# First MLP block moved into the last two steps of the mixer, in one program with it

**Trace summary.** One profiled execution on the slowest core, in us unless ns is written; L12 is line 12 of the kernel. 1 busy time (PEld: TensorE's weight loads), 2 busy tenths in 40 slices (PEclk: granted clock), 3 DMA queues, 4 the chain that ended last, 5 costly groups with the idle time before them and its releaser, 6 DMA issues. The chain is left out here.

```text
span 1801.9 us, 26342 instructions
## 1 busy us (share of the span) xinstructions
PE 1656.9 (92%) x8965; PEld 1390.1 (77%) x8965; DVE 1079.8 (60%) x2298; ACT 803.7 (45%) x1723; POOL 607.2 (34%) x792
## 2 busy tenths in 40 slices
PE   5999995999999999999999999988989989899884
PEld 4898984788888888877887888767877778778773
DVE  7788854543556554675334234457776777777772
ACT  4676662322323322121222222237777777776860
POOL 5455543111111111432111112374354344344422
PEclk9899996999999999999999999989999999999996
DMA  3000001100101101231011111200000000000000
GB/s 125 30 25 13 1 1 42 57 24 20 30 27 40 34 25 38 80 109 62 15 33 37 27 37 48 80 24 13 1 13 1 13 7 7 13 1 13 13 7 19
DMA packets 32968, 54.27 MB, mean 30 GB/s; under 512 B 3840, under 2 KB 9120, under 8 KB 32832
## 3 DMA queue, kind: packets, MB, share of 16 engines
q1 hardware_dynamic: 32832, 52.55, 9.5%
HBM read 43.10 MB, written 9.44 MB: 29 GB/s over the span
## 5 line engine op out<-in xcount | busy, mean ns | idle before, releaser
L1190 POOL TENSOR_TENSOR m_a_lo<-m_prod,m_a_hi 128x512 fp32r<-128x512 f32 x100 | 134.5, 1345 | 636.2 <-ACT m_a_hi L1264 636.1
L1260 ACT ACTIVATE m_prod<-t_ps 128x512 f32<-128x512 f32 x100 | 59.9, 599 | 539.4 <-PE t_ps L112 539.4
L1414 DVE TENSOR_TENSOR m_prod<-m_prod,t_ps 128x512 f32<-128x512 f32 x100 | 68.8, 688 | 381.9 <-ACT m_prod L1260 381.8
L1951 ACT ACTIVATE t_p<-t_ps,t_nmax 128x128 f32<-128x128 f32 (+1 forms) x512 | 181.7, 426 | 71.2 <-DVE t_nmax L2048 70.5
L2048 DVE TENSOR_REDUCE t_nmax<-t_ps 128x2 f32<-128x512 f32 (+1 forms) x192 | 132.0, 688 | 74.9 <-PE t_ps L2129 41.0
L2054 DVE TENSOR_TENSOR t_pT_lo<-t_ps,t_pT_hi 128x512 fp32r<-128x512 f32 x192 | 131.3, 684 | 38.5 <-ACT t_pT_hi L1944 37.8
L1944 ACT ACTIVATE t_pT_hi<-t_ps 128x512 fp32r<-128x512 f32 x192 | 116.8, 608 | 53.6 <-PE t_ps L2138 53.1
L110 PE MATMUL t_ps<-m_hT_hi,m_w_hi 128*128 128x512 f32 x312 | 121.5, 389 | 0.7 <-DVE f_w_lo L1306 0.7
L112 PE MATMUL t_ps<-m_hT_hi,m_w_lo 128*128 128x512 f32 x312 | 121.5, 389 | 0.0
L111 PE MATMUL t_ps<-m_hT_lo,m_w_hi 128*128 128x512 f32 x312 | 121.4, 389 | 0.0
L2138 PE MATMUL t_ps<-consts,t_p 128*128 128x128 f32 x768 | 115.7, 273 | 0.0
(11 more groups left out here) (287 smaller groups left out, 4710.1 us busy)
## 6 DMA issues: line engine op xcount, KB each, us to landing
m_raw<-in_w_mlp SPq DMA_DIRECT2D x75, 256.0 KB, 2.7
a_xt<-in_x SPq DMA_DIRECT2D x8, 512.0 KB, 3.6
t_yl<-in_x SPq DMA_DIRECT2D x16, 256.0 KB, 4.1
x_store<-stream SPq DMA_DIRECT2D x4, 1024.0 KB, 5.3
t_yl<-x_store SPq DMA_DIRECT2D x16, 256.0 KB, 2.7
out<-t_yl SPq DMA_DIRECT2D x16, 256.0 KB, 2.0
m_raw<-in_w_attn SPq DMA_DIRECT2D x10, 256.0 KB, 2.7
a_att<-in_w_mixer SPq DMA_DIRECT2D x8, 256.0 KB, 2.8
```

What stands on the lines that cost most here:

```text
L1190: pool.tensor_tensor(a_lo[:, n % 2, :], prod[:, :], f(a_hi[:, n % 2, :]), ALU.subtract).then_inc(lo, 1)
L1414: dve.tensor_tensor(prod[:, :], prod[:, :], ps[:, U + TURN_AT["unit", n, 0] % 2, :], ALU.mult).then_inc(prodd, 1)
L1951: last = act.activation(p[:, u % 2, h * width:(h + 1) * width], ps[:, S + u % 2, h * width:(h + 1) * width], ACT.Exp, bias=nmax[:, u % 3, ...
```

**Starting point.**

| | us |
|---|---|
| median of 3 runs | 1799.0 (1798.86 to 1800.97) |
| the profiled execution, its own time | 1803.77 |
| its span in the trace | 1801.9 |
| TensorE busy (share of the span) | 1656.9 (92%) |
| VectorE busy | 1079.8 (60%) |
| ScalarE busy | 803.7 (45%) |
| GpSimd busy | 607.2 (34%) |

**Task.**

```
# x: 8 batches of 256 tokens, 512 wide; rms = x * rsqrt(mean(x*x) + 1e-5) * w
h = x + mamba2(rms(x, ln1))                       # mixer: chunks of 128, 4 heads
x1 = h + (silu(rms(h, ln2) @ gate.T) * (rms(h, ln2) @ up.T)) @ down.T     # 1792 hidden
x2 = x1-normed LoRA MLP (hidden 1376, rank 16), residual
x3 = attention (32 heads, 8 of keys and values, rope), residual
out = linear with weights unpacked from bit planes (4 or 8 bits, chosen by norm) + bias
```

**Patch.** Mixer, MLPs and attention become one program, and the barrier between them is gone. In step 6 of the mixer the engines also take the statistics and the feed of block 0 and the first three weight pieces; in step 7, the last, the next pieces, the statistics of block 1, and gate and up of units 0 and 1 for block 0 (unit 1's up stands behind the mixer's last output product) with unit 0's silu, product and split. The feed of block 1 moves from unit 0's turn to the turns of units 1 and 2. Weights are taken in the order of FIRST_PIECES. The PSUM banks of the mixer are renumbered, and all buffers of the later stages are laid by hand over mixer buffers that have become free. Several signals are merged into fewer semaphores. The number of matmuls stays. The diff is shown without changes of indentation.

```
@@ -132,12 +158,8 @@
 MISC_BEFORE, MISC_BANK = misc_turns()
 
 
-def mixer(nc, d, consts, stream, hT):
-
-
+def mixer(nc, d, consts, stream, hT, m, ps):
     NW, RAW = 14, 4
-    with ExitStack() as ctx:
-    m = Memory(nc, ctx)
     w_hi = m.sb("a_w_hi", [P, NW, 512], F32R)
     w_lo = m.sb("a_w_lo", [P, NW, 512], F32R)
     vecs = m.sb("a_vecs", [P, VEC_COLS])
...
@@ -185,8 +207,7 @@
     y = m.sb("a_y", [P, 2, HEADS, P])
     y_hi = m.sb("a_y_hi", [P, 2, HEADS, P], F32R)
     y_lo = m.sb("a_y_lo", [P, 2, HEADS, P], F32R)
-    ps = m.banks("a_ps")
-    RING, SC, CSB, YB, SMALL, MISC = 0, 2, 3, 4, 5, 6
+    RING, SMALL, CSB, YB, SC, MISC = (0, 2), 1, 3, 4, 5, 6
     dt_ps, cs_ps = ps[:, SMALL, 0:2 * HEADS], ps[:, SMALL, 2 * HEADS:4 * HEADS]
     dtT_ps = ps[0:HEADS, SMALL, SEQ:2 * SEQ]
...
@@ -360,10 +379,11 @@
                 c_low(f_, 2)
             if there(b):
                 y_low(b, 0)
+                if b == BATCH - 1:
+                    unit_low(0)
                 y_low(b, 1)
 
-    @block.scalar
-    def _(act):
+    def scalar_program(act, piece, feed, silu_of, high_of):
         def weight_high(n):
             if n < 10:
                 act.wait_ge(w_scaled, n + 1)
...
@@ -497,6 +517,9 @@
                 cs_out(f_)
             if there(b):
                 state_high(b)
+            if b == BATCH - 1:
+                piece(3)
+                piece(4)
             if there(f_):
                 silu_pair(f_, 0)
                 tapped(f_, 2)
...
@@ -518,7 +541,17 @@
                 silu_z(f_, 3)
             if there(b):
                 y_high(b, 0)
+            if b == BATCH - 2:
+                piece(0)
+                piece(1)
+            if b == BATCH - 1:
+                silu_of(0)
+                high_of(0)
+                piece(5)
+            if there(b):
                 y_high(b, 1)
+            if b == BATCH - 2:
+                piece(2)
             if there(f_):
                 silu_z(f_, 4)
                 kx_high_(f_)
@@ -527,11 +560,13 @@
                     weight_high(n)
             if there(f_):
                 exponential(f_, 0)
+            if b == BATCH - 2:
+                feed(0, 0)
+                feed(0, 1)
             if there(g):
                 softplus(g)
 
-    @block.vector
-    def _(dve):
+    def vector_program(dve, feed_stats, tokens, piece, feed, product_of):
         def weight_low(n):
             dve.wait_ge(w_high, n + 1)
             dve.tensor_tensor(w_lo[:, n, :], wide(raw(n)), f(w_hi[:, n, :]), ALU.subtract).then_inc(w_low, 1)
...
@@ -679,6 +714,8 @@
                 weight_low(3)
             if there(b) and there(e):
                 statistics(e)
+            if b == BATCH - 2:
+                feed_stats(0)
             if there(f_):
                 convolve(f_, 0)
             if b == -1:
@@ -712,8 +749,22 @@
                 normalise(e)
             if there(g):
                 softplus_in(g)
+            if b == BATCH - 2:
+                tokens(0, 0)
+            if b == BATCH - 1:
+                piece(3)
+                piece(4)
+                feed_stats(1)
+                product_of(0)
             if there(b):
                 gate(b, 1)
+            if b == BATCH - 2:
+                piece(0)
+                piece(1)
+                piece(2)
+            if b == BATCH - 1:
+                piece(5)
+                piece(6)
             if there(e):
                 normalise_again(e)
             if b == -1:
@@ -722,6 +773,9 @@
             if there(f_):
                 kx_split(f_)
                 exponents(f_, 0)
+            if b == BATCH - 2:
+                tokens(0, 1)
+                feed(0, 0)
             if there(b):
                 residual(b, 0)
             if there(g):
@@ -731,9 +785,10 @@
                 side_of(f_, 0)
             if there(b):
                 residual(b, 1)
+            if b == BATCH - 2:
+                feed(0, 1)
 
-    @block.tensor
-    def _(pe):
+    def tensor_program(pe, feed, fed, gate, up):
         def misc_free(what, b):
 
             use = MISC_BEFORE[what, b]
...
@@ -873,6 +928,8 @@
                 project(f_, 0)
                 cumulate(f_)
                 project(f_, 1)
+            if b == BATCH - 1:
+                fed(0)
             if there(b):
                 decays(b, 1)
                 scores(b, 1)
@@ -882,8 +939,13 @@
                 state(b)
             if there(f_):
                 project(f_, 2)
+            if b == BATCH - 1:
+                gate(0, 0, 0)
             if there(b):
                 values(b, 0)
+            if b == BATCH - 1:
+                up(0, 0, 0)
+                gate(0, 0, 1)
             if there(g):
                 h_turned(g)
             if there(f_):
@@ -899,9 +961,24 @@
                 kx_turned(f_)
                 decays(f_, 0)
                 scores(f_, 0)
+            if b == BATCH - 2:
+                pe.wait_ge(z_done, 2 * BATCH)
+                pe.wait_ge(csv_done, BATCH)
+                feed(0, 0)
             if there(b):
                 output(b, 0)
+            if b == BATCH - 2:
+                pe.wait_ge(lsub, 4 * (2 * b + 3))
+                feed(0, 1)
+            if there(b):
                 output(b, 1)
+            if b == BATCH - 1:
+                pe.wait_ge(lsub, 8 * BATCH)
+                pe.wait_ge(ecs_done, BATCH)
+                up(0, 0, 1)
+
+    signals = {"h_tp": h_tp, "silu": silu, "proj": proj, "sc": sc, "res": res, "out_mm": out_mm}
+    return Programs(sync_program, gpsimd_program, scalar_program, vector_program, tensor_program, signals)
 
 
 UNIT = 3 * 512
...
@@ -940,6 +1017,15 @@
         (("lut", 1),), (("attn", 7),), (("lut", 2),), (("attn", 8), ("attn", 9)), (("lut", 3),))
 
 
+
+FIRST_PIECES = ((0, 0), (0, 1), (1, 0), (0, 2), (1, 1), (1, 2), (2, 0), (2, 1), (2, 2))
+HIGH_EARLY, LOW_EARLY = 6, 7
+
+FEED_SPOTS = {(0, 0, 1): (1, 0), (0, 0, 2): (1, 1)} | {(g, i, j): (b, j) for (g, i), b in FEEDS_AT.items() if (g, i) != (0, 0)
+                                                       for j in range(2)}
+FEED_AHEAD = (0, 0, 2)
+
+
 def weight_pieces():
...
@@ -1122,9 +1199,11 @@
                 sp.wait_ge(stored, 16 * e)
             sp.dma_start(x1_out[:, e * TPB:(e + 1) * TPB, :], stream[:, e * TPB:(e + 1) * TPB, :]).then_inc(stored, 16)
 
+        sp.wait_ge(mix["h_tp"], 2 * BATCH)
         sp.dma_start(ln2[:, :], d["ln2"]).then_inc(ln_in, 16)
         for q in PIECES_AT[None]:
             load_piece(q)
+        sp.wait_ge(mix["sc"], 2 * BATCH)
         sp.dma_start(planes, d["planes"][:, 0:TREE_BITS, :]).then_inc(tree_in, 16)
         sp.dma_start(powers, d["bits"][:, 1, :]).then_inc(tree_in, 16)
         sp.dma_start(entries, d["luts"][:, :, 0:16]).then_inc(tree_in, 16)
...
-            n = unit_at(g, i, j)
+        def unit_low(n):
             pool.wait_ge(hi, n + 1)
             if n >= 2:
                 pool.wait_ge(down, n - 1)
             pool.tensor_tensor(a_lo[:, n % 2, :], prod[:, :], f(a_hi[:, n % 2, :]), ALU.subtract).then_inc(lo, 1)
+
+        mixer_program(pool, feed_roots, unit_low)
+        feed_roots(1)
+        for g, i, j in spots():
+            n = unit_at(g, i, j)
+            if n:
+                unit_low(n)
             if (g, i) in ENDS_AT:
                 if j == 0:
                     end_roots(ENDS_AT[g, i])
...
@@ -1226,6 +1309,10 @@
                 to, g = weight(q, True)
                 if g >= 2:
                     act.wait_ge(down, units_to(g - 1))
+                elif g == 1:
+                    act.wait_ge(mix["out_mm"], 2 * BATCH)
+                else:
+                    act.wait_ge(mix["proj"], PAIRS * (BATCH - 1) + (3 * u + part) // 2 + 1)
                 act.activation(to, raw[:, q % RAW, :], ACT.Copy).then_inc(w_high, 1)
 
         def feed_high(b, half):
...
-            piece_high(q)
-        for g, i, j in spots():
-            n = unit_at(g, i, j)
+        def unit_silu(n):
             act.wait_ge(gate_up, n + 1)
             if n:
                 act.wait_ge(lo, n)
             act.activation(prod[:, :], ps[:, G + TURN_AT["unit", n, 0] % 2, :], ACT.Silu).then_inc(silu, 1)
+
+        def unit_high(n):
             act.wait_ge(prodd, n + 1)
             if n >= 2:
                 act.wait_ge(down, n - 1)
             act.activation(a_hi[:, n % 2, :], prod[:, :], ACT.Copy).then_inc(hi, 1)
-            if (g, i) in FEEDS_AT and j < 2:
-                feed_high(FEEDS_AT[g, i], j)
+
+        mixer_program(act, piece_high, feed_high, unit_silu, unit_high)
+        for q in PIECES_AT[None][HIGH_EARLY:]:
+            piece_high(q)
+        for g, i, j in spots():
+            n = unit_at(g, i, j)
+            if (g, i, j) == FEED_AHEAD:
+                feed_high(*FEED_SPOTS[g, i, j])
+            if n:
+                unit_silu(n)
+                unit_high(n)
+            if (g, i, j) in FEED_SPOTS and (g, i, j) != FEED_AHEAD:
+                feed_high(*FEED_SPOTS[g, i, j])
```

(243 more changed lines are left out.)

2254 lines of the change are left out of this document (1062 added, 1192 removed).

**After the run.** New time over old: 0.9879, so faster.

The changed kernel takes 1778.15 us (median of 4 runs, 1776.11 to 1781.89) against 1799.99 us for the kernel before, measured beside it: a ratio of 0.9879, with a 95% interval of 0.9867 to 0.989, or 21.8 us less. The profiled execution has a span of 1780.1 us.

A forecast was written before the change was run, and what follows sets the result against it. TensorE was taken to set the pace on both sides of the seam. There 23.5 us idle plus about 9 us missing clock gave 32.5 us, less 4.5 returning: 1799 - 28 = 1771 us, 8 times in 10 between 1764 and 1780.

The forecast's parts named there:

- What the seam could give: Between mixer and first MLP block: 23.5 us idle TensorE plus about 9 us of missing clock, 28 of 32.5 us won.
- What comes back at the seam: In the last mixer steps and first MLP block: 4.5 us return through a TensorE wait, added queued work and a residual.
- The other two that were named: VectorE and ScalarE work queued ahead of last splits; last residual before first down product; within the 4.5 us, unpriced singly.
- That nothing else would change: Whole kernel: no matmul added or removed, so the seam's 32.5 us is all the change can win.
- The barrier: Between the programs at the seam: the change takes it away; no size of its own was given.
- The other side: Last two mixer steps: shared memory and queued pieces hold TensorE, clock falls, 1804 us; slower by over 0.2% chance 0.04.

**Why the prediction held, and where a step of it did not.**

The main cause of the outcome is the refilled seam between the mixer and the first MLP block. From the key split of the last mixer batch to the fifth turn of an MLP unit the kernel takes 68.43 us where it took 94.94, 26.5 us less, as TensorE no longer stands there for short chains of the other engines. The kernel was forecast at 1771 us, between 1764 and 1780; it takes 1778.15. That it stayed inside is partly luck: no term named the 7.0 us that the MLPs lose, and none the 4.1 us that the mixer wins, without which it would have taken 1782 us.

- **What the seam could give.** The prediction read 23.5 us of idle TensorE and some 9 us of half clock between 270 and 330 us of the kernel before, and took 28 of those 32.5 us as won. The 9 us are a little low: busy time times missing clock, stretch by stretch, is 10.3 us by its own rows, and half of the 19.5 us that the trace has TensorE busy at the lower level is 9.8 us, so there were 33.2 us to win. The traces say 26.5 us were won. The mechanism was right in both halves: with gate and up of the first two units put back behind the mixer the kernel took 1788.29 us, and TensorE stood 5.33 us for the last attention split again. With the statistics, feed and weight pieces put back too, it took 1804.74 us and TensorE stood 6.31 us for the first normalised tokens.
- **What comes back at the seam.** The forecast wait of some 2 us at the head of the last step, until VectorE has split block 0, was 1.98 us in the trace. The other two that were named, for the last attention splits and for the residual of the last batch, do not show. TensorE's other waits there are 0.49 us for a split of the mixer's output and 0.96 us for the tokens of block 1, 3.4 us in all. What was missed is what follows the first: the granted clock is 0.66 from 270 to 280, matmuls start 0.43 us apart, and the records of the clock hold the lower level for 6.8 us, which is 3.4 us lost. So 6.8 us came back instead of 4.5, which closes the sum: 33.2 less the 26.5 won is 6.7. Behind the same wait of 1.98 us in the changed kernel with its weights and tokens moved back to multiples of 512 bytes, the lower level lasted 3.4 us and 1.7 us were lost, so this price varies. The clock has two levels, 1.2 and 2.4 GHz, in this trace. The Trainium skill's page "TensorE: Matmul & The Clock Gate", section "Part 1: The HAM clock gate (the "warmup" mystery)", lists the same two states, and the trace agrees: its records hold 0.50 and 1.00 alone, with 0.43 and 0.23 us from one matmul to the next.
- **That nothing else would change.** This step failed. The prediction held that the change adds and removes no matmul, and so counted the pace of all others as fixed at 0.23 us. The buffers had moved, and the pace with them: the MLPs' unchanged turns take 7.0 us more (826.19 to 833.22 us), the rest 1.2 us more (for which no run shows the cause), and the mixer's steps 4.1 us less (214.51 to 210.42 us). The kernel before with nothing but three pads of 64, 288 and 160 bytes in its memory took 1806.13 us against 1800.35 us. The changed kernel with its weights and tokens back at multiples of 512 bytes took 1771.61 us, and its MLPs 826.70 us. That is close to the time that was forecast, but not by the pace alone: the mixer is 2.8 us slower in it than in the changed kernel, and the seam 1.9 us faster, most of it by the shorter half clock.
- **The barrier.** It was named as something taken away, without a price. With everything else put back, barrier and early loads together were worth 3.1 us of the seam in the traces and 1.4 us in the medians, which is not clear of the spread of the runs.
- **The other side.** The forecast risk was that pieces queued ahead of the mixer's own links hold TensorE as long as the seam did. The mixer's last step before the seam, from the seventh to the eighth key split, took 29.49 us against 29.67 us before: VectorE was busy 9.73 of 10 us from 260 to 270 and still held TensorE only for the 1.98 us.

**What to carry to other kernels.**

Where one stage ends in short chains on the other engines, pull the next stage's work into it in two parts: first the work that makes its inputs ready (14.9 us here), then the products that fill the drain (8.5 us). Removing the barrier, together with loading the first weights early, was worth 3.1 us in the traces and 1.4 us in the medians. When a change also lays buffers anew, compare the start-to-start distance of a product that was not touched, in both traces, before explaining the total: a quarter of the forecast gain (7.0 of 28 us) can be gone in places where no line changed. And a wait of 2 us that looks cheap on TensorE costs more when the clock falls behind it: 1.7 us more in one kernel here and 3.4 us in the other.

**What the runs showed of the hardware that was not expected.**

The pace of these matmuls (float32 halves, 128x128 stationary, 512 columns moving) depends on where both operands start in memory. With both at multiples of 512 bytes gate and up started 226 to 228 ns apart; with weights at 448 or tokens at 288 modulo 512, or both, 230 to 236 ns. Tokens alone moved by 288 bytes made the kernel 7.0 us slower (1807.43 against 1800.44 us), weights alone 6.0 us (1806.39 us). The Trainium skill, page "SBUF — State Buffer", section "Operand start alignment", states the legal starts, multiples of the element size, 4 bytes for fp32. All starts here obey that rule, being multiples of 32 bytes, and among them the traces show differences of 3 to 4% in pace (226.0 against 232.5 ns, 227.3 against 235.5 ns).

Multiples of 512 are not the whole rule. The down products with only the tokens moved had both their operands at multiples of 512 and still started 230 ns apart in the mean. In the mixer, tokens start at 384 modulo 512 throughout. Within a run of its 256-column projections the products of the high halves started 119.8 ns apart with weights at 384, 115.8 ns (changed kernel) and 115.1 ns (kernel before with pads) with weights at 448, and 119.7 ns with weights at 0. So it is a matter of the pair, and a mechanism was not found. Whether both gains can be had at once, weights of the mixer at 448 and weights and tokens of the MLPs at 0, wasn't tried.
